# A preln attention and MoE kernel: new prologue, loads and statistics spread over the steps, low queries issued by ScalarE

### Which function is being tuned?

```python
x = L0_attn_x_bld                    # 32 x 256 x 128, float32
x = x + attn(layernorm(x), ...)      # latent attention, 16 heads of 64, latent of 32
x = x + ffn(layernorm(x), ...)       # 8 experts of 256 hidden units
# attn
q = einsum('bld,dhk->blhk', x, Wq)
latent = einsum('bld,dc->blc', x, Wkv_down)
k = einsum('blc,chk->blhk', latent, Wk_up)
v = einsum('blc,chk->blhk', latent, Wv_up)
s = softmax(causal(einsum('bqhd,bkhd->bhqk', q, k) / sqrt(64)))
out = einsum('bqhd,hdo->bqo', einsum('bhqk,bkhd->bqhd', s, v), Wout)
# ffn
gates = softmax(rmsnorm(x @ gate_w.T + gate_b) * rms_w / 0.5)
g = top1(gates); norm_g = g / (g + 1e-06)
h = gelu(einsum('nd,edh->neh', x, w1) + b1)
out = ((einsum('neh,ehd->ned', h, w2) + b2) * norm_g).sum over e
```

### What does the change do?

SyncE loads the key weights first, the query weights in two halves, and `x` in 16 pieces of four tiles, four of them ahead of the steps; the rest of `x` and the weights of the feed-forward part are issued in the steps. The weight products are formed in another order. Batch 1 puts its queries in `On` and `rdb` instead of `q_hi` and `q_lo`. Statistics of one batch are taken in each step. In the steps ScalarE issues the four copies of the low queries, and it sends the maxima ahead of the third output copy instead of behind it, the high row without waiting for the low one.

```diff
+        PIECES = NT // FIRST
+        HEAD = 3
+        AHEAD = HEAD * FIRST // QT
+        x_in = [sem(f"x_in{i}") for i in range(PIECES)]
...
+        def queries_of(b):
+
+            return (On[:, :, :].bitcast(F32R), rdb[:, :, :].bitcast(F32R)) if b == 1 else (q_hi, q_lo)
...
+                half = H * HD // 2
+                sp.dma_start(wk_sb, Wk_up.rearrange("c h k -> c (h k)")).then_inc(wk_in, 16)
                 sp.dma_start(X[:, 0:FIRST, :], x_tiles[:, 0:FIRST, :]).then_inc(x_in[0], 16)
-                sp.dma_start(wq_sb, Wq.rearrange("d h k -> d (h k)")).then_inc(wq_in, 16)
-                sp.dma_start(wk_sb, Wk_up.rearrange("c h k -> c (h k)")).then_inc(wk_in, 16)
-                sp.dma_start(wv_sb, Wv_up.rearrange("c h k -> c (h k)")).then_inc(wk_in, 16)
-                sp.dma_start(X[:, FIRST:SQ, :], x_tiles[:, FIRST:SQ, :]).then_inc(x_in[1], 16)
+                for n in range(2):
+                    sp.dma_start(wq_sb[:, half * n:half * n + half],
+                                 Wq.rearrange("d h k -> d (h k)")[:, half * n:half * n + half]).then_inc(wq_in[n], 16)
+
+                def load_x(n):
+                    sp.dma_start(X[:, FIRST * n:FIRST * n + FIRST, :], x_tiles[:, FIRST * n:FIRST * n + FIRST, :]).then_inc(x_in[n], 16)
+
+                load_x(1)
+                sp.dma_start(wv_sb, Wv_up.rearrange("c h k -> c (h k)")).then_inc(wv_in, 16)
                 sp.dma_start(wo_sb, Wout.rearrange("(g a) k o -> (a k) g o", a=2)).then_inc(wo_in, 16)
-                for n in range(1, 4):
-                    sp.dma_start(X[:, SQ * n:SQ * n + SQ, :], x_tiles[:, SQ * n:SQ * n + SQ, :]).then_inc(x_in[n + 1], 16)
-                sp.dma_start(w1_raw[:, :, :], w1.rearrange("e d f -> d e f")).then_inc(ffn_in, 16)
-                sp.dma_start(w2_raw[:, :, :], w2.rearrange("e (a p) d -> p (e a) d", p=P)).then_inc(ffn_in, 16)
-                sp.dma_start(gw[:, :], gate_w).then_inc(gw_in, 16)
-                sp.dma_start(gate_rows[:, 0, :], gate_b.rearrange("(o e) -> o e", o=1)).then_inc(gw_in, 16)
-                sp.dma_start(gate_rows[:, 1, :], rms_w.rearrange("(o e) -> o e", o=1)).then_inc(gw_in, 16)
-                sp.dma_start(b2_rows[:, :], b2).then_inc(b2_in, 16)
-                sp.dma_start(b1_rows[:, :], b1.rearrange("e (a p) -> (e a) p", p=P)).then_inc(b1_in, 16)
+                for n in range(2, HEAD):
+                    load_x(n)
+
+                def load_w(n):
+
+                    e, a = n % 4 * 2, n % 4 * 4
+                    if n < 4:
+                        sp.dma_start(w1_raw[:, e:e + 2, :], w1.rearrange("e d f -> d e f")[:, e:e + 2, :]).then_inc(ffn_in, 16)
+                    else:
+                        sp.dma_start(w2_raw[:, a:a + 4, :], w2.rearrange("e (a p) d -> p (e a) d", p=P)[:, a:a + 4, :]).then_inc(ffn_in, 16)
+
+                def load_small():
+                    sp.dma_start(gw[:, :], gate_w).then_inc(gw_in, 16)
+                    sp.dma_start(gate_rows[:, 0, :], gate_b.rearrange("(o e) -> o e", o=1)).then_inc(gw_in, 16)
+                    sp.dma_start(gate_rows[:, 1, :], rms_w.rearrange("(o e) -> o e", o=1)).then_inc(gw_in, 16)
+                    sp.dma_start(b2_rows[:, :], b2).then_inc(b2_in, 16)
+                    sp.dma_start(b1_rows[:, :], b1.rearrange("e (a p) -> (e a) p", p=P)).then_inc(b1_in, 16)
 
                 def stack_q(b, r, u):
 
 
-                    for k, src, done in ((0, q_hi, q_hi_done), (2, q_hi, q_hi_done), (1, q_lo, q_lo_done)):
-                        sp.wait_ge(done, 2 * b + 2)
+                    sp.wait_ge(q_hi_done, 2 * b + 2)
+                    for k, src in ((0, q_hi), (2, q_hi)):
                         for t in range(NG):
                             sp.dma_start(Qs[u][k * C:(k + 1) * C, G * t:G * t + G, :].bitcast(F32),
                                          src[t * C:(t + 1) * C, :, :].bitcast(F32)).then_inc(q_stacked[u][t], 16)
...
                             sp.dma_start(rdb[:, t, s * P:s * P + P],
                                          rden[NG * s + t::2 * NG, :].unsqueeze(1).to_broadcast([P // (2 * NG), 2 * NG, P])).then_inc(rdb_in, 16)
 
-                stack_q(0, 0, 0)
-                stack_q(1, 0, 1)
+                def stack_first(b):
+
+
+                    hi, lo = queries_of(b)
+                    for t in range(NG):
+                        for k, src, done in ((0, hi, q_hi_done), (2, hi, q_hi_done), (1, lo, q_lo_done)):
+                            sp.wait_ge(done, 2 * b + 2)
+                            sp.dma_start(Qs[b][k * C:(k + 1) * C, G * t:G * t + G, :].bitcast(F32),
+                                         src[t * C:(t + 1) * C, :, :].bitcast(F32)).then_inc(q_stacked[b][t], 16)
+
+                stack_first(0)
+                stack_first(1)
+                load_x(HEAD)
 
                 def step(i, r, u, ahead):
                     if later(i, 1):
                         spread_sums(i - 1)
+                    if i % 2 == 0 and HEAD + 1 + i // 2 < PIECES:
+                        load_x(HEAD + 1 + i // 2)
+                    elif i % 2 and i // 2 < 8:
+                        load_w(i // 2)
+                    elif i // 2 == 8:
+                        load_small()
                     if ahead >= 2:
                         stack_q(i + 2, *turn(r, u, 2))
                 batches(sp, step)
...
                 low_xT(0)
-                root(FIRST, SQ - FIRST, 2)
+                root_piece(1)
                 low_xT(1)
-                root(SQ, SQ, 4)
+                for n in range(2, HEAD):
+                    root_piece(n)
...
-                    if isinstance(i, int) and i in (1, 2):
-                        root(SQ * (i + 1), SQ, 4 * i + 3)
+                    if i and AHEAD - 1 + i < B:
+                        root_batch(AHEAD - 1 + i)
...
-                act.wait_ge(wT_ready, 1)
                 act.wait_ge(k_zeroed, 1)
                 act.wait_ge(zeroed, 7)
-                act.activation(wqT, SB_[:, 0:2, :].rearrange("p a (g d) -> p (a g) d", d=D), ACT.Copy).then_inc(wT_copied, 1)
+                act.wait_ge(kT_ready, 1)
                 for s in range(2):
                     half = slice(HD * s, HD * s + HD)
-                    act.activation(wkT[half, :, s, :], SB_[half, 2, 0:H // 2 * C].rearrange("p (g c) -> p g c", c=C),
-                                   ACT.Copy).then_inc(wT_copied, 1)
-                act.activation(wvT, SB_[:, 2, H // 2 * C:H * C].rearrange("p (g c) -> p g c", c=C), ACT.Copy).then_inc(v_copied, 1)
+                    ins = act.activation(wkT[half, :, s, :], SB_[half, 2, 0:H // 2 * C].rearrange("p (g c) -> p g c", c=C), ACT.Copy)
+                ins.then_inc(kT_copied, 1)
+                for n in range(2):
+                    act.wait_ge(qT_ready, n + 1)
+                    act.activation(wqT[:, 4 * n:4 * n + 4, :], SB_[:, n, :].rearrange("p (g d) -> p g d", d=D),
+                                   ACT.Copy).then_inc(qT_copied, 1)
+
+                def copy_v():
+                    act.wait_ge(vT_ready, 1)
+                    act.activation(wvT, SB_[:, 2, H // 2 * C:H * C].rearrange("p (g c) -> p g c", c=C), ACT.Copy).then_inc(v_copied, 1)
 
                 def copy_A():
                     act.wait_ge(A_ready, 1)
-                    act.activation(A_hi[:, :, :].rearrange("p h c -> p (h c)"), SA[:, 0, :], ACT.Copy, scale=float(HD) ** -0.5)
-                    act.activation(A_full, SA[:, 0, :], ACT.Copy, scale=float(HD) ** -0.5).then_inc(A_copied, 1)
+                    act.activation(A_hi[:, :, :].rearrange("p h c -> p (h c)"), SA[:, 0, :], ACT.Copy,
+                                   scale=float(HD) ** -0.5).then_inc(A_copied, 1)
 
                 def copy_vo():
                     act.wait_ge(vo_ready, 1)
...
                             act.wait_ge(q_stacked[before[1]][t], 16 * 3 * (before[0] + 1))
                     for k in range(2):
                         act.wait_ge(q_ready, 2 * b + k + 1)
-                        act.activation(columns(q_hi, k), banks[1 - k][:, :], ACT.Copy).then_inc(q_hi_done, 1)
+                        act.activation(columns(queries_of(b)[0], k), banks[1 - k][:, :], ACT.Copy).then_inc(q_hi_done, 1)
 
                 def stack_m(b, r, u):
 
-                    act.wait_ge(m_done, b + 1)
-                    for k, src in enumerate((m_hi, m_lo)):
+                    for k, src, done in ((0, m_hi, mhi_done), (1, m_lo, m_done)):
+                        act.wait_ge(done, b + 1)
                         act.dma_start(Qs[u][KS + k:KS + k + 1, :, :].rearrange("o h (s q) -> o (h s) q", q=P).bitcast(F32),
                                      src[:, :].bitcast(F32)).then_inc(m_stacked[u], 16)
+
+                def stack_low(b, u, some):
+                    act.wait_ge(q_lo_done, 2 * b + 2)
+                    for t in some:
+                        act.dma_start(Qs[u][C:2 * C, G * t:G * t + G, :].bitcast(F32),
```

(116 more changed lines are left out.)

### Where does the old version spend its time?

The page is one execution under the profiler, slowest core; times in us unless marked ns, Lnnn a source line. Parts: engine busy times, 40 slices in busy tenths (PEclk is TensorE's granted clock), DMA queues, the critical chain, the costliest instruction groups (busy, mean ns, idle before and its releaser), DMA issues. The chain is left out here.

```text
span 1010.8 us, 26183 instructions
## 1 busy us (share of the span) xinstructions
PE 955.0 (94%) x8846; PEld 797.2 (79%) x8846; DVE 792.2 (78%) x3274; ACT 641.4 (63%) x989; POOL 522.2 (52%) x483
## 2 busy tenths in 40 slices
PE   5489999999999999999999987999999999999997
PEld 4478888888888888888888755888888888888886
DVE  4789888888889898888888864677777777777775
ACT  3036464555555554645464454788888888888886
POOL 2138766676757575757676566433333333333330
PEclk9579999999999999999999978999999999999999
DMA  9625546464555455555555400000000000000000
GB/s 272 156 66 121 137 112 145 107 148 110 130 125 133 117 138 120 128 127 120 132 121 135 103 27 22 1 12 13 19 10 10 10 10 10 10 10 10 10 12 21
DMA packets 73648, 81.43 MB, mean 81 GB/s; under 512 B 11876, under 2 KB 59012, under 8 KB 73540
## 3 DMA queue, kind: packets, MB, share of 16 engines
q1 hardware_dynamic: 70324, 78.96, 32.4%
q10 hardware_dynamic: 3216, 1.07, 0.4%
HBM read 7.64 MB, written 4.19 MB: 12 GB/s over the span
## 5 line engine op out<-in xcount | busy, mean ns | idle before, releaser
L568 DVE CUSTOM_DVE_ANT_0 scores_q<-scores_q,mask 128x128 f32<-128x128 f32 x1008 | 324.5, 398 | 16.1 <-PE scores_q L871 14.2
L660 DVE TENSOR_TENSOR Qstack<-probs,Qstack 128x512 fp32r<-128x512 f32 x256 | 176.9, 691 | 92.2 <-ACT probs L506 90.8
L969 PE MATMUL bank<-Qstack 128*128 128x512 f32 x768 | 218.7, 393 | 6.0 <-DVE Qstack L660 5.8
L447 ACT ACTIVATE probs<-scores_k 128x1536 f32<-128x1536 f32 x126 | 183.0, 1452 | 60.7 <-PE scores_k L886 60.1
L324 POOL TENSOR_SCALAR_AFFINE_SELECT probs<-probs 128x512 f32<-128x512 f32 x256 | 161.7, 656 | 59.8 <-ACT probs L447 59.2
L969 PEld LDWEIGHTS bank<-Qstack 128*128 128x128 f32 x768 | 143.3, 188 | 40.8 <-issue 9.2
L504 ACT ACTIVATE Qstack<-scores_q,b_col 128x512 fp32r<-128x512 f32 x192 | 132.3, 689 | 46.2 <-PE scores_q L962 31.9
L437 ACT ACTIVATE O<-bank 128x256 f32<-128x256 f32 x128 | 45.9, 382 | 167.9 <-PE bank L900 133.8
L568 DVE DVE_READ_ACCUMULATOR2_ANT qmax<- 128x1 f32 x1024 | 147.7, 144 | 0.8
L506 ACT ACTIVATE probs<-scores_q,b_col 128x512 f32<-128x512 f32 x192 | 130.7, 681 | 0.0
L962 PE MATMUL scores_q<-q_hi,Qstack 128*128 128x512 f32 x384 | 123.4, 403 | 0.0
(11 more groups left out here) (157 smaller groups left out, 1701.5 us busy)
## 6 DMA issues: line engine op xcount, KB each, us to landing
Qstack<-q_hi SPq DMA_DIRECT2D x256, 128.0 KB, 2.3
Qstack<-q_lo SPq DMA_DIRECT2D x128, 128.0 KB, 2.5
rdb<-rden SPq DMA_DIRECT2D x256, 64.0 KB, 2.0
out<-probs SPq DMA_DIRECT2D x16, 256.0 KB, 2.3
w_raw<-in_L_ffn_w SPq DMA_DIRECT2D x1, 1024.0 KB, 10.9
X<-in_L_attn_x_bld SPq DMA_DIRECT2D x1, 768.0 KB, 6.9
probs<-in_L_attn_Wq SPq DMA_DIRECT2D x1, 512.0 KB, 4.8
probs<-in_L_attn_Wout SPq DMA_DIRECT2D x1, 512.0 KB, 8.3
```

The lines of the kernel that those rows point to most:

```text
L447: act.activation(Pr[(NG * u + t) % PR][:, 0:PG], bank[:, :, :].rearrange("p a q -> p (a q)"), ACT.Exp).then_inc(exp_done, 1)
L568: ins = dve.tensor_tensor_reduce(part, part, late, 1.0, MASKED, ALU.add, ALU.max, qmax[:, G * t + j, min(a_, 1):min(a_, 1) + 1])
L660: dve.tensor_tensor(h_lo[k % NH], hid[k % NH], h_hi[k % NH].bitcast(F32), ALU.subtract).then_inc(hlo_done, 1)
L969: ins = pe.matmul(sum_banks[u][:, :], ws[:, k, :], hs[k % NH], start=(k == 0 and m == 0), stop=(k == HC - 1 and m == 2))
```

### How fast was the old version?

| | |
|---|---|
| time, median of 3 | 1015.75 us (1011.85 to 1019.89) |
| profiled execution, its own time | 1012.54 us |
| its span | 1010.8 us |
| busy: TensorE / VectorE / ScalarE / GpSimd | 955.0 / 792.2 / 641.4 / 522.2 us |
| mean granted TensorE clock | 0.968 |
| first transposed scores of step 0 (PE L884) | 53.68 us |
| TensorE busy in 300 to 540 us | 234.26 of 240 us |
| granted clock, windows of 10 us from 0 to 60 us | 1.00, 1.00, 0.90, 0.50, 0.50, 0.50 |

### What happened to the run time?

Faster: a run takes 2.5% less time than it did.

The changed kernel takes 989.54 us (median of 4 runs, 988.49 to 991.37) beside 1015.52 us for the kernel before (median of 4 runs, one more than before the prediction; 1011.85 to 1019.89): 26.0 us less, a ratio of 0.9751 with a 95% interval of 0.9712 to 0.9789. The profiled execution took 988.49 us, its span is 986.8 us, 24.0 us shorter than the 1010.8 us of before.

A forecast was written before the change was run, and what follows sets the result against it. One chain sets the prologue's pace, then TensorE is busy nearly all the time, so only delays to it count. Sum: 1015.75 - 13 (prologue) - 3 (statistics) - 3 (maxima) + 1 (ScalarE's issues) = 997.75, said as 998 us, 80% range 989 to 1008.

The forecast's parts named there:

- the prologue: Before the first full step: the chain to batch 0's maxima starts them near 26 us instead of 39.5, minus 13 us.
- The direction: Whole kernel: faster by over 1% at 0.86, within 1% at 0.10, slower by over 1% at 0.04.
- Statistics in step 0, minus 3 us: Step 0 loses three statistics pieces of about 1.5 us each on VectorE; minus 3 us, as part hides.
- the forecast of 16 us up to the end of the first steps: Prologue and step 0: minus 13 us for earlier maxima and minus 3 us for the statistics leaving step 0.
- The maxima in the steps, minus 3 us: Steps: the maxima's low row, sent before the third output copy, comes about 0.6 us sooner; minus 3 us.
- ScalarE's issues, plus 1 us: Steps: four ScalarE issues each, two just before the last exponential; mostly hidden, plus 1 us over all steps.
- The net of minus 2 us: Steps: minus 3 us for the earlier maxima against plus 1 us for ScalarE's issues.
- The slack: Steps: GpSimd, masking behind the last exponential, is in its sums for 2.49 us, so most of the delay hides.
- The late exponential: Steps: ScalarE's issues start the last exponential, before at 308.28, up to 0.7 us later.
- The rival: Each of 30 steps grows by the unhidden 0.7 us, plus 21 us, near 1018 us; slower by over 1%: 0.04.

### Why was the prediction right on the prologue and too small on the steps?

**The direction, and the prologue (right).** The forecast was 998 us with a range of 989 to 1008, and the kernel took 989.5 us, at the range's lower edge. The claim was that the prologue is one chain (weight product, batch 0's queries, their copies into the stack, batch 1's queries, maxima), and that the maxima of batch 0 would start near 26 us instead of 39.5, for 13 us. They start at 25.27 us, and the transpose behind them came 14.25 us earlier: 8.9 us because the first copy is issued earlier, 3.0 us because the first scores follow it sooner, 2.4 us because the maxima no longer wait for batch 1's queries. This is the main cause of the gain: with the new prologue, loads and statistics alone, the issues in the steps left as they were, the kernel took 998.78 us beside 1013.04 us for the kernel before, 14.3 us of the 26. (With the 9.2 us of the steps below this makes 23.5; the other 2.5 are the difference of the two medians of the kernel before, 1015.52 and 1013.04 us.)

**What in the prologue carries it (right in what it names, shown for two parts, one part not named).** With every load ahead of the first stack copies, as before, SyncE issued the first of these at 27.00 instead of 18.12 us and the kernel took 997.89 us, 8.4 us more; so the early weight product alone cannot bring them forward. With batch 1's queries put back in the shared buffer, they waited for batch 0's last copy until 28.01 us and the kernel took 995.68 us, 6.1 us more. The parts are gates in series, and each one put back holds the chain by itself. The early weight product (queries at 14.53 instead of 19.85 us) was read from the two traces and not run alone. The first of the late loads shows how the queue was blocked: 14 issues of `x` took SyncE 13.7 us there, while the same kind of issue took it about 0.5 us each in the new prologue.

Not named is the order of the first copies: high, high, low for each group of heads, instead of all high ones ahead of all low ones. With every load issued early the first copy left at 27.00 us, as in the kernel before (26.98), and still the first scores came at 31.96 instead of 35.16 us, 3.2 us sooner. In the changed kernel this stretch is 3.0 us shorter than before, of the 14.25. That the order does it is read from the traces and was not run alone.

**Statistics in step 0, minus 3 us (wrong, and near in number by luck).** The prediction read three pieces of 1.5 us on VectorE as time on the path. With them back, and 28 more tiles in the prologue, both with every load issued early, the kernel took 996.65 us, no more than the 997.89 us of the same kernel without, and its step 0 19.16 us beside 18.73. VectorE has the room: in that prologue it waits for the copies, and in step 0 TensorE, at a granted clock of 0.50, was busy for 4.86 of the 5 us from 50 to 55 us, in which the pieces ran. The changed kernel did gain 2.25 us in its first two steps, 1.26 of them in the second, which had a mean granted clock of 0.92 before and 1.00 after. So the forecast of 16 us up to the end of the first steps, beside 16.5 measured, leaves out the order of the first copies (3.0 us) and counts the statistics, which gave nothing that these runs show.

**The maxima in the steps, minus 3 us, and ScalarE's issues, plus 1 us (the step that failed most).** Right was the place: the 5.7 us that TensorE waited for the maxima's low row are down to 0.6 us. The net of minus 2 us was too small: the 25 steps from batch 3 to 28, measured from one transpose of the maxima on TensorE to another, got 5.1 us shorter, 4.1 of them waits of TensorE (4.9 us before, 0.8 after, those for ScalarE's output copies included). With the issues of the steps put back in the changed kernel it took 998.78 us, 9.2 us more; this is more than the 5.1, as its profiled execution waited longer (8.0 us in the same 25 steps) and had a stretch at a lower clock. Whether the loads in the steps made the waits longer is open. Three things were missed.

- The second remedy. The low queries' four copies were issued by SyncE right ahead of the maxima. With only them back on SyncE the waits stayed at 1.0 us, with only the maxima back behind the third output copy at 1.1 us, with both back they were 7.9 us. Each of the two suffices, and the prediction priced only one. It took ScalarE's issues as a mere cost, where with the low queries alone back on SyncE the kernel took 993.60 us, 4.1 us more. How much of that is the issue order is open: in the profiled execution 2.5 us of it lie in the first two steps, one of which had a lower clock.
- The price of a wait. With both back, a wait of 1.40 us on TensorE was followed by some 6 us at a granted clock of 0.50 (1.2 GHz), and the step lasted 21.06 instead of 16.9 us. The page "TensorE: Matmul & The Clock Gate" of the Trainium skill, section "HAM oscillation — how this bites in real kernels", tells of such a pattern, a wait on a DMA after which the matmuls run cold. The trace agrees for this one wait; the other eleven, up to 1.11 us, were not followed by a lower clock. In this trace the 25 steps took 10.98 us more than in the changed kernel's, 7.2 of them more waiting and 2.8 the lower clock. The other three runs have no trace, so that the 9.2 us of the medians can't be split in the same way.
- The slack. The late exponential starts 1.06 us instead of 0.05 us behind GpSimd's sums and still ends with them, GpSimd waits 0.16 us for it in the step looked at, and the shortest steps take 16.88 us after and 16.89 us before, so the plus of 1 us was nothing.

The page "DMA: Bandwidth & Descriptors" of the Trainium skill, section "Issuing engines are not separate DMA queues", says that issuing from several engines saves only the time of issuing. The trace agrees: per copy the median from issue to landing rose, from 2.3 to 3.8 us for the high and from 2.5 to 3.9 us for the low queries, while eight high and four low issues no longer stand in one row of about 8 us on SyncE.

**The rival.** The strongest way to a slower kernel was the whole delay of the last exponential, 0.7 us in each of 30 steps, near 1018 us. The delay came, about 1 us, and the steps from batch 3 to 28 got shorter by 5.1 us all the same.

### What carries over to other kernels?

In a prologue look at the queue that must send the first product: every load issued ahead of it that is not needed yet, and every buffer that two batches share, is a gate, and they have to be opened together. Issue the copies in the order in which the first use needs them. Where a row arrives just too late in a tight loop, list everything issued right ahead of it on any queue as well as the order on its own; and look at the granted clock behind each wait of the busiest engine, as a wait can cost more than its length: here one of twelve did. Work on an engine's busy list is worth something only where that engine, at that place, is the one that is waited for.

### What did the runs show that was not expected?

- A wait of TensorE of 1.40 us was followed by about 6 us at a granted clock of 0.50, at a cost of 2.8 us beyond the wait. The length of the wait alone does not decide it in these traces: near the end of step 0 TensorE waits for VectorE's maxima in all eight of them, for 1.75 to 2.11 us, and the granted clock fell in or just behind this wait in five and stayed in three. The changed kernel, where it stayed, and the one with the low queries back on SyncE, where it fell (a row, and a window behind it, of each):

```profile
54.02 0.27 PE L998 MATMUL scores_q<-ident,qmax 128*32 128x128 f32 x1 [2.10 <-DVE qmax L637]
56.00:58.00 2.00, 2.00 (x59) 1.63 (x50) 1.17 (x4) 0.59 (x2) 0.00 (x0) 1.00 0.07 20
55.65 0.36 PE L994 MATMUL scores_q<-ident,qmax 128*32 128x128 f32 x1 [2.11 <-DVE qmax L633]
56.00:58.00 2.00, 2.00 (x33) 1.47 (x36) 1.86 (x9) 0.00 (x0) 0.56 (x1) 0.50 0.91 205
```

- In the step from batch 1 to 2, where TensorE is busy nearly all the time, this fall has a price. It took 16.88 to 17.05 us in the three executions with a mean granted clock of 1.00, 18.21 to 18.54 us in the four with 0.91 to 0.93, and 19.70 us in the one with 0.85. A difference of 1 to 3 us between two executions can be this alone.
- In the prologue and step 0 the clock hardly mattered: with the maxima sent as before the granted clock was 1.00 from 20 to 50 us, and step 0 took 18.75 us; in the changed kernel it was 0.50 from 30 to 45 us, and step 0 took 18.50 us. There VectorE's maxima are the pace: TensorE waits 4.25 us for them ahead of the first transpose and 1.79 and 2.10 us ahead of the second, in the kernel before and the changed one.
- The changed kernel's four runs lie closer together: 988.49 to 991.37 us, beside 1011.85 to 1019.89 us before. That this comes from the waits is not shown: the kernel with all 7.9 us of them back ranges over 4.4 us (996.58 to 1001.01), and the one with the low queries back on SyncE, with 1.0 us of them, over 5.6 us (992.02 to 997.61).
